# Sums of exponentials in an attention kernel: ones products in three pieces, VectorE's block chain with PSUM operands, other tiles for side work

**Profiler page.** How to read it: one execution, slowest core, us unless ns; L and a number is a source line. 1 busy time by engine, 2 the same in 40 slices (tenths; PEclk the granted TensorE clock), 3 DMA queues, 4 the chain that set the end, 5 groups by cost and what they waited for, 6 DMA issues and landing times. The chain is left out here.

```text
span 2095.8 us, 84812 instructions
## 1 busy us (share of the span) xinstructions
PE 1854.4 (88%) x33792; PEld 1050.1 (50%) x33792; DVE 1547.0 (74%) x1302; ACT 1532.8 (73%) x2243; POOL 1703.6 (81%) x915
## 2 busy tenths in 40 slices
PE   8489898999998998989999999999898999998566
PEld 4245554555454554555554555555454555454353
DVE  5468778777878787877878777878787787877654
ACT  6378787877777887878777778778787878776330
POOL 0189999989998999989999999999998999998210
PEclk9789999999999999999999999999999999999678
DMA  9801111111111011111111111111111111110365
GB/s 260 251 14 37 54 37 54 37 54 37 43 36 43 26 39 52 37 54 37 54 37 44 40 50 31 34 41 37 54 37 54 37 54 37 43 37 30 136 262 182
DMA packets 56001, 132.72 MB, mean 63 GB/s; under 512 B 15723, under 2 KB 16619, under 8 KB 54827
## 3 DMA queue, kind: packets, MB, share of 16 engines
q1 hardware_dynamic: 55355, 126.07, 19.8%
q10 hardware_dynamic: 240, 0.88, 0.1%
HBM read 78.10 MB, written 38.63 MB: 56 GB/s over the span
## 5 line engine op out<-in xcount | busy, mean ns | idle before, releaser
L675 POOL TENSOR_TENSOR sampled_acc_g<-sampled_acc_g,sampled_probs_g 128x768 f32<-128x768 f32 x672 | 1244.2, 1852 | 91.6 <-ACT sampled_probs_g L619 46.0
L482 PE MATMUL sampled_s_ps<-sampled_q,sampled_k 97*32 97x384 f16 x13840 | 916.6, 340 | 114.6 <-ACT sampled_probs_g L619 97.8
L831 DVE TENSOR_REDUCE sampled_acc_v<-sampled_probs_v 128x768 f32<-128x2304 f32 x288 | 810.0, 2813 | 207.6 <-ACT sampled_probs_v L619 193.7
L619 ACT ACTIVATE sampled_probs_g<-sampled_s_ps 128x768 f32<-128x768 f32 x864 | 700.2, 810 | 185.5 <-PE sampled_s_ps L482 168.7
L619 ACT ACTIVATE sampled_probs_v<-sampled_s_ps 128x768 f32<-128x768 f32 x864 | 699.5, 810 | 154.5 <-PE sampled_s_ps L482 121.8
L482 PEld LDWEIGHTS sampled_s_ps<-sampled_q,sampled_k 97*32 97x32 f16 x13840 | 315.5, 98 | 458.4 <-ACT sampled_probs_g L619 239.5
L567 PE MATMUL sampled_y_ps<-sampled_probs_v,sampled_v 128*32 128x192 f32 x6912 | 458.9, 339 | 0.0
L567 PE MATMUL sampled_y_ps<-sampled_probs_g,sampled_v 128*32 128x192 f32 x6912 | 456.1, 338 | 0.0
L567 PEld LDWEIGHTS sampled_y_ps<-sampled_probs_v,sampled_v 128*32 128x32 f32 x6912 | 205.3, 114 | 124.0 <-issue 53.7
L567 PEld LDWEIGHTS sampled_y_ps<-sampled_probs_g,sampled_v 128*32 128x32 f32 x6912 | 205.9, 113 | 103.8 <-issue 32.3
L644 POOL TENSOR_TENSOR sampled_acc_g<-sampled_acc_g,sampled_acc_v 128x768 f32<-128x768 f32 x97 | 193.2, 1992 | 35.2 <-DVE sampled_acc_v L831 20.9
(11 more groups left out here) (161 smaller groups left out, 1425.8 us busy)
## 6 DMA issues: line engine op xcount, KB each, us to landing
t_all<-sampled_t_now SPq DMA_DIRECT2D x17, 576.0 KB, 3.1
sampled_q<-qk_hi SPq DMA_DIRECT2D x66, 144.0 KB, 2.8
sampled_k<-qk_hi SPq DMA_DIRECT2D x66, 144.0 KB, 3.2
sampled_v<-v_scr SPq DMA_DIRECT2D x33, 288.0 KB, 4.3
x_in<-in_x SPq DMA_DIRECT2D x32, 288.0 KB, 4.6
sampled_feat<-in_x SPq DMA_DIRECT2D x32, 288.0 KB, 4.2
x_tok_scr<-sampled_x_tok SPq DMA_DIRECT2D x16, 576.0 KB, 2.8
out<-sampled_f_later SPq DMA_DIRECT2D x32, 288.0 KB, 4.3
```

Source lines behind the costliest of these rows:

```text
L482: last = nc.tensor.matmul(s_ps[t % 2][g * CI:(g + 1) * CI, b, 0:HALF], k[j][:, kt * P + g * CI:kt * P + (g + 1) * CI], q[j][:, cols], star ...
L619: nc.scalar.activation(probs_of(t).rearrange("p (b i) -> p b i", b=2), s_ps[t % 2][:, :, 0:HALF], ACT.Exp).then_inc(exp_done, 1)
L675: nc.gpsimd.tensor_tensor(acc[:, :], first, probs_of(t), ALU.add).then_inc(add_g, 2 if kt == 3 else 1)
L831: nc.vector.tensor_reduce(acc_of(sbi, done % BATCHES)[:, :], probs_v[:, low:low + BATCH, :].rearrange("p r i -> p i r"), AX.X, ALU.add).th ...
```

**Starting point.**

- time, median of 3 runs: 2089.93 us (2089.59 to 2096.49)
- profiled execution, its own time: 2098.03 us
- its span: 2095.8 us
- TensorE busy: 1854.4 us (88%)
- VectorE busy: 1547.0 us (74%)
- ScalarE busy: 1532.8 us (73%)
- GpSimd busy: 1703.6 us (81%)
- 500 to 1000 us: TensorE, VectorE, ScalarE, GpSimd busy: 461.64, 385.29, 395.99, 458.27 us
- granted clock, 500 to 1000 us: 0.97 of full speed

**Task.**

```python
kb = concatenate([k[:1], k[:-1]])      # the image before; ka, va: the image after
def attend(kk, vv):
    f = einsum('nqd,nkd->nqk', q, kk)  # 2304 x 2304 per image, depth 32
    a = softmax(f, axis=-1)
    y = einsum('nqk,nkd->nqd', a, vv)
    return einsum('nqd,cd->nqc', y, Wz) + bz
x = attend(kb, vb) + attend(ka, va) + features
t = to_tokens(x)
t = t + linear_attention(layer_norm(t))
t = t + expert_ffn(layer_norm(t))      # top 8 tokens per expert
```

**Patch.** The ones products are cut into three pieces, at tiles 2, 4 and 7 of a block instead of all at tile 6; the first two pieces wait for VectorE's sums alone, the third for GpSimd's join. In VectorE's chain for a block, the normalised result of the second neighbour is written into PSUM in place, and added from there; the largest reciprocal per block is replaced by the smallest denominator, read from PSUM, with one reciprocal at the end. The projection goes from tile 13 to 14, the residual from tile 14 to 16. The side units, the centring, the squares, the variances and their readers get new tiles.

```diff
--- before.py
+++ after.py
@@ -27,7 +27,7 @@
 RING = 12
 BATCH, BATCHES = 3, 3
 COLS = HW // 2
-DEN_AT, PROJECT_AT = 6, 13
+DEN_AT, NORM_DEN_AT, PROJECT_AT, RESIDUAL_AT = (2, 4, 7), 8, 14, 16
 CHUNK = 384
 SAMPLE = 64
 DEN_LIMIT = 1e30
@@ -173,7 +173,7 @@
                     nc.vector.tensor_copy(by_tile[:, BLOCKS - 1:NT:NT - BLOCKS], ends).then_inc(vt_copied, 1)
 
 
-def attend(nc, a, t_all, sample, worst=None, worst_inverse=None):
+def attend(nc, a, t_all, sample, worst=None, least=None):
 
 
 
@@ -203,7 +203,7 @@
         ident16 = sb("ident16", [P, P], F16)
         w_z = sb("w_z", [P, 4, C])
         b_z, b_z2 = sb("b_z", [P, 1]), sb("b_z2", [P, 1])
-        recip, y_one = sb("recip", [P, QG]), sb("y_one", [P, QG])
+        recip = sb("recip", [P, QG])
         y_sum = sb("y_sum", [P, NSB, QG])
         chunks = 1 if sample else HW // CHUNK
         max_part = sb("max_part", [P, KT, chunks])
@@ -238,7 +238,7 @@
         sum_v, add_g, joined, den_done = sem("sum_v"), sem("add_g"), sem("joined"), sem("den_done")
         recip_done, y_done, y_free, y_summed = sem("recip_done"), sem("y_done"), sem("y_free"), sem("y_summed")
         z_ready, t_written, t_saved, worst_done = sem("z_ready"), sem("t_written"), sem("t_saved"), sem("worst_done")
-        worst_i_done = sem("worst_i_done")
+        least_done = sem("least_done")
         shift_set, rows_cast, sample_in = sem("shift_set"), sem("rows_cast"), sem("sample_in")
         row_in = [sem(f"row_in{j}") for j in range(2)]
 
@@ -275,7 +275,7 @@
         row_units = [("row", ())]
         shift_units = score_units + row_units
         UNITS = len(shift_units)
-        SHIFT_AT = (74, 80, 86, 92)
+        SHIFT_AT = (72, 80, 88, 90)
         plan = []
         if sample:
             plan += [(SHIFT_AT[u], kind, (0, u, what), "v") for u, (kind, what) in enumerate(shift_units)]
@@ -284,14 +284,15 @@
                 for u, (kind, what) in enumerate(shift_units):
                     plan.append((j * PAIR_TILES + 9 + 32 * u // UNITS, kind, (1 - j, u, what), "v"))
 
-        IN_AT, SUM_AT, CENTRE_AT, SQUARE_AT = (17, 65), (24, 72), (26, 74), (28, 78)
-        VAR_AT, RSTD_AT, NORM_AT, BACK_AT = (34, 84), (38, 89), (42, 94), (49, 98)
+        IN_AT, BACK_AT = ((16, 18, 19), (66, 68, 70)), ((48, 52, 53), (98, 100, 101))
+        SUM_AT, CENTRE_AT, SQUARE_AT = (25, 72), (25, 75), ((33, 34, 38), (78, 79, 81))
+        VAR_AT, RSTD_AT, NORM_AT = (39, 82), (41, 88), (42, 92)
         for r in range(2):
-            plan += [(IN_AT[r] + 2 * i, "in", (r, i), "a") for i in range(NT // 3)]
-            plan += [(BACK_AT[r] + 2 * i, "back", (r, i), "a") for i in range(NT // 3)]
-        plan += [(48, "gram", (), "v"), (51, "gram_v", (), "a"), (55, "mix", (), "v")]
-        plan += [(58 + 2 * c, "mixed", (c,), "v") for c in range(NCH)]
-        plan += [(104 + 2 * c, "logits", (c,), "v") for c in range(COLS // 2 // LCH)]
+            plan += [(IN_AT[r][i], "in", (r, i), "a") for i in range(NT // 3)]
+            plan += [(BACK_AT[r][i], "back", (r, i), "a") for i in range(NT // 3)]
+        plan += [(47, "gram", (), "v"), (50, "gram_v", (), "a"), (55, "mix", (), "v")]
+        plan += [((58, 60, 63)[c], "mixed", (c,), "v") for c in range(NCH)]
+        plan += [((103, 106)[c], "logits", (c,), "v") for c in range(COLS // 2 // LCH)]
         plan.sort(key=lambda x: x[0])
         L = len(plan)
         L_V = sum(x[3] == "v" for x in plan)
@@ -493,15 +494,18 @@
 
             return n * NSB + (0 if sbi == 0 else sbi - NSB)
 
-        def denominators(pe, n, sbi):
+        def denominators(pe, n, sbi, i):
 
             _, _, bank, acc = before(sbi)
-            pe.wait_ge(joined, n * SBS + (sbi + 1))
-            for i, part in enumerate(acc):
-                for g in range(4):
-                    last = nc.tensor.matmul(bank[g * CI:(g + 1) * CI, QG:2 * QG], ones[:, :], part[:, g * QG:(g + 1) * QG],
-                                            start=i == 0, stop=i == BATCHES - 1, skip_group_check=True)
-            last.then_inc(den_done, 1)
+            if i < BATCHES - 1:
+                pe.wait_ge(sum_v, n * SUM_V + (BATCHES * sbi + i))
+            else:
+                pe.wait_ge(joined, n * SBS + (sbi + 1))
+            for g in range(4):
+                last = nc.tensor.matmul(bank[g * CI:(g + 1) * CI, QG:2 * QG], ones[:, :], acc[i][:, g * QG:(g + 1) * QG],
+                                        start=i == 0, stop=i == BATCHES - 1, skip_group_check=True)
+            if i == BATCHES - 1:
+                last.then_inc(den_done, 1)
 
         def out_project(pe, n, sbi):
             _, s, bank, _ = before(sbi)
@@ -568,11 +572,13 @@
                                                 probs_of(t)[:, g * QG:(g + 1) * QG],
                                                 start=kt == 0, stop=kt == KT - 1, skip_group_check=True)
                     last.then_inc(pv_done, 1)
-                    if kt == DEN_AT:
-                        denominators(pe, n, sbi)
+                    for i, at in enumerate(DEN_AT):
+                        if kt == at:
+                            denominators(pe, n, sbi, i)
                     if kt == PROJECT_AT and before(sbi)[0] == 1:
                         out_project(pe, n, sbi)
-            denominators(pe, IMAGES, 0)
+            for i in range(len(DEN_AT)):
+                denominators(pe, IMAGES, 0, i)
             out_project(pe, IMAGES, 0)
 
         def read_by_scalar(act, n, i):
@@ -623,7 +629,7 @@
                             read_by_scalar(act, n, i)
                     for r in range(2):
                         for i in range(NT // 3):
-                            if t == SQUARE_AT[r] + 2 * i:
+                            if t == SQUARE_AT[r][i]:
                                 square_tokens(act, n, r, i)
                         if t == RSTD_AT[r]:
                             inverse_deviation(act, n, r)
@@ -754,7 +760,7 @@
                 dve.sem_inc(dma, 16)
             if worst is not None:
                 nc.vector.memset(worst[:, :], 0.0).then_inc(worst_done, 1)
-                nc.vector.memset(worst_inverse[:, :], 0.0).then_inc(worst_i_done, 1)
+                nc.vector.memset(least[:, :], 1.0).then_inc(least_done, 1)
             nc.vector.memset(ones[:, :], 1.0).then_inc(consts_set, 1)
             nc.vector.memset(eps[:, :], 1e-5).then_inc(consts_set, 1)
 
@@ -787,19 +793,18 @@
                 if worst is not None:
                     dve.wait_ge(worst_done, n * SBS + (sbi + 1))
                     nc.vector.tensor_tensor(worst[:, :], worst[:, :], bank[:, QG:2 * QG], ALU.max).then_inc(worst_done, 1)
+                    dve.wait_ge(least_done, n * SBS + (sbi + 1))
+                    nc.vector.tensor_tensor(least[:, :], least[:, :], bank[:, QG:2 * QG], ALU.min).then_inc(least_done, 1)
                 nc.vector.reciprocal(recip[:, :], bank[:, QG:2 * QG]).then_inc(recip_done, 1)
                 dve.wait_ge(recip_done, n * SBS + (sbi + 1))
-                if worst is not None:
-                    dve.wait_ge(worst_i_done, n * SBS + (sbi + 1))
-                    nc.vector.tensor_tensor(worst_inverse[:, :], worst_inverse[:, :], recip[:, :], ALU.max).then_inc(worst_i_done, 1)
                 if j == 0:
                     nc.vector.tensor_tensor(y_sum[:, s, :], bank[:, 0:QG], recip[:, :], ALU.mult).then_inc(y_done, 1)
                     dve.wait_ge(y_done, n * SBS + (sbi + 1))
                     dve.sem_inc(y_free, 1)
                 else:
-                    nc.vector.tensor_tensor(y_one[:, :], bank[:, 0:QG], recip[:, :], ALU.mult).then_inc(y_done, 1)
+                    nc.vector.tensor_tensor(bank[:, 0:QG], bank[:, 0:QG], recip[:, :], ALU.mult).then_inc(y_done, 1)
                     dve.wait_ge(y_done, n * SBS + (sbi + 1))
-                    nc.vector.tensor_tensor(y_sum[:, s, :], y_sum[:, s, :], y_one[:, :], ALU.add).then_inc(y_summed, 1)
+                    nc.vector.tensor_tensor(y_sum[:, s, :], y_sum[:, s, :], bank[:, 0:QG], ALU.add).then_inc(y_summed, 1)
 
             def residual(n, sbi):
 
@@ -831,9 +836,9 @@
                         nc.vector.tensor_reduce(acc_of(sbi, done % BATCHES)[:, :],
                                                 probs_v[:, low:low + BATCH, :].rearrange("p r i -> p i r"),
                                                 AX.X, ALU.add).then_inc(sum_v, 1)
-                    if kt == DEN_AT + 2:
+                    if kt == NORM_DEN_AT:
                         normalise(n, sbi)
-                    if kt == PROJECT_AT + 1 and before(sbi)[0] == 1:
+                    if kt == RESIDUAL_AT and before(sbi)[0] == 1:
                         residual(n, sbi)
                     for r in range(2):
                         if t == SUM_AT[r]:
```

(10 more changed lines are left out.)

**Effect.** Faster: a run takes 2.4% less time than it did.

The changed kernel takes 2040.78 us in the median of 4 runs (2038.66 to 2042.01); the kernel before took 2089.76 us beside it (2084.93 to 2096.49). The ratio is 0.9762, 95% interval 0.9734 to 0.9791: 49 us, 2.4% faster. The forecast was 72 us less.

The account below looks back on a forecast made before the run. The prediction took GpSimd's chain of adds as nearest to bounding the attention stage, with TensorE possibly taking over. Its terms, 26 + 34 + 12 = 72 us less, gave 2018 us, in a range of 1988 to 2056.

Parts of the forecast that it names:

- The first term: Attention stage: VectorE's addition and a minimum reading PSUM cut mutual waiting with GpSimd's adds and joins, 26 us back.
- The second term: Attention stage: first round's squares eight tiles after the centring, not two, cut ScalarE's wait and TensorE's stalls, 34 us.
- The third term: GpSimd's joins: shorter VectorE work and a ones product one tile later halve their 24.6 us idle, 12 us.
- The third ones product one tile later: TensorE's ones work: claimed, together with shorter VectorE work, to halve the joins' idle 24.6 us, 12 us for both.
- The strongest way to a slower kernel: Later squares, residual, third product stall ScalarE or TensorE some 2 us more an image than saved: about 2120 us; slower 0.06.

**Why the prediction was right in its direction and range, and where its steps failed.**

The forecast was 2018 us, in a range of 1988 to 2056; measured were 2040.8 us. The main cause of the 49 us is that GpSimd, whose chain of adds comes nearest to bounding the attention stage, waits less for the others. Its busy time is 1703.6 us in both kernels, while its idle time before adds, joins and centrings fell by 53.7 us, from 161.2 to 107.5; the profiled spans fell by 58.9 us, from 2095.8 to 2036.9. In that, its wait for exponentials fell from 78.6 to 31.0 us and its wait for VectorE's block sum from 20.9 to 0.

**What bounds the kernel.** The forecast took GpSimd's chain as the nearest bound and its idle time as what could be won. The runs agree: in seven changed kernels GpSimd's busy time stayed within 1701.9 to 1708.8 us, and the span's change against before followed that of its idle plus busy time within 6 us. That GpSimd is the bound is read from this and not tested by a run that changes its own work.

The forecast left 67 of 113 us of idle time before adds and joins, and 71.7 us were left (64.5 + 7.2, in the like stretch). That is close partly by luck. Of the 112.6 us only 64.7 had another engine behind them (44.9 for exponentials, 19.8 for VectorE's sum); most of the rest were small gaps between adds, which stayed. And two sizes were left out: the idle time before the first add of each block, which fell from 24.5 to 4.2 us, and the centring's, which rose from 1.8 to 9.3 us. Without the gain before the first adds the time would have been about 2061 us (2040.8 + 20.3, an estimate from these rows), outside the range.

**The first term, less interference between VectorE and GpSimd, 26 us: wrong, it gave nothing.** The forecast took the two VectorE operations of the block chain with both inputs in SBUF, on average 1602 and 993 ns long, as what lengthens GpSimd's joins and adds. They were the side that was held up: with VectorE's chain alone changed GpSimd's busy time went only from 1703.6 to 1702.1 us. What lengthens GpSimd's work is VectorE's normalising of tokens, which the change leaves as it is: a join or add that begins while it runs takes 2.8 to 3.0 us instead of 1.82. That happened 32 times, twice an image, in each of the eight traces, and no other add or join took over 2.1 us. The change only moved where it strikes, from one join and one add of an image to two joins: mean adds went from 1852 to 1828 ns, mean joins from 1992 to 2173 ns. The mistake was to take a long operation on each side as proof that they hold up each other, without a look at which one starts first. The Trainium skill, "SBUF — State Buffer", section "SBUF: two separate sides", says that GpSimd and a VectorE operation with two SBUF inputs take a shared port pair as an exclusive lock: whoever starts first has it for the whole instruction. The trace agrees: VectorE's 1.36 us operation that began at 774.33 us lengthened the join that began at 774.51 us by 1.04 us.

**The second term, ScalarE no longer waiting for the centring, 34 us: about right alone, but not for the reason given.** With the first round's squares alone moved to tiles 33, 34 and 38 the kernel got 29.0 us faster, and with the squares and the changed chain alone it reached a ratio of 0.9724, as good as the whole change at 0.9762. But with the squares put back inside the whole change the ratio was 0.9706: no loss. The forecast took TensorE's stops of 3.20 us as the cost. With the squares back TensorE waited 94.3 us for exponentials over the span (97.8 before, 50.3 in the whole change), yet GpSimd waited 22.7 us for them, less than the 31.0 of the whole change. So this waiting of TensorE's cost little, as long as GpSimd had exponentials in store. The stops behind the squares were shorter there than before, though: ScalarE waited at most 1.5 us at a time for the centring instead of 2.8, as the whole change also centres one tile earlier, and TensorE then stopped 1.84 us instead of 3.20. How much of the squares' gain the earlier centring, the other new tiles and the shorter chain each take over is not shown by a run of its own.

**The third term, shorter VectorE work for the joins, 12 us: right in mechanism, too small.** With the chain alone changed the kernel took 2065.6 us, 25.7 us less, the largest single part beside the squares. GpSimd's 20.9 us of waiting for VectorE's sum ended altogether, where half was forecast, and its wait for exponentials fell by 13 us as well, which was not in the sum.

**The third ones product one tile later, counted for the same term: wrong.** TensorE's wait in front of this product rose from 21.3 to 43.1 us over the span. Once an image it stops there 2.19 us for a stretched join; before, such a stop was 1.07 us. With the three pieces alone, projection and residual left, the kernel was no faster (2097.4 us, ratio 1.0023): VectorE was late, and GpSimd waited 45.5 us for its sums instead of 20.9. That it was late because the third piece comes later is read from these waits.

**The strongest way to a slower kernel** was that later work leaves too few tiles for its consumers. It did not outweigh the gain, but a wait of the like kind is seen: with the side units' tiles alone the gain was 7.8 us, as the centring waited 17.9 us for the means and the joins 16.4 us for the sum. In the whole change the shorter chain brings this to 8.2 us and to nothing. That the shorter chain is why the tiles fit is argued from these waits; the chain and the new tiles without the pieces were not run together, so what the pieces are worth beside the others stays open. Open too is which tile among the others does the squares' work when these are put back.

**What to carry to other kernels.**

When an in-order engine bounds a stage, add up its idle time by what ended it, over all of its groups and without the small gaps that have none, and ask of each part of a change which of those idle times it removes. A stop of an engine that runs ahead counted here only where GpSimd ran dry behind it. Before calling two long operations mutual interference, look in the timeline which starts first and which one grows. Parts of such a schedule are not worth the same alone as together: here VectorE's chain, the side units' tiles and the three pieces gave 25.7, 7.8 and -6.2 us alone and, with the later projection and residual, 49 together, and two small edits, the chain and the first round's squares, made as much.

**What the runs showed of the hardware.**

Beside a GpSimd that adds nearly without pause, it was the short VectorE operation with both inputs in SBUF that got longer: an addition of 128x192 elements took 1576 ns in the mean over 49 (359 at the least), and the same sum with one input from PSUM 354 ns, while GpSimd's busy time changed by only 1.5 us when these went away. The longer one, the normalising of 128x1152 elements, 1.36 us in the cases shown, got in ahead of a join or add twice an image and cost GpSimd a microsecond each time, in all eight traces.

Two stops of TensorE were followed by about 3 us at the lower clock: granted 0.52 from 706.6 to 709.6 us after a wait of 2.19 us for a join in the changed kernel, and 0.50 from 711.5 to 714.5 us in the kernel before, after its stop of 3.20 us that ended at 709.77 us. Not every such stop was followed so: with the chain and the squares alone TensorE still stopped for up to 2.8 us, and the granted clock from 170 to 1850 us was 1.00, against 0.96 before and 0.96 after the whole change. With the squares put back in the whole change its mean over the span was 0.953 against 0.945.
